# One preparation stage for node norm, edge tables and the first node terms of a two-part graph network

## The chip, the cores and the metric

The kernel runs on one core of one Trainium2 chip. The metric is the device time of one execution in microseconds (us), lower is better. The core has five engines with instruction streams of their own: TensorE (PE; its weight loads are PEld), VectorE (DVE), ScalarE (ACT), GpSimd (POOL) and SyncE (SP), and 16 DMA engines that all issuers share. The engines meet only at semaphores.

## The reference, cut to what matters

There are N = 12500 nodes with 96 features and E = 400000 edges, sorted by their destination. First a two-layer network adds to x, then a gated one:

```
h = max(layernorm(x), 0)
for i in 0, 1:                          # L0
    agg = segment_sum((h @ W0[i] + b0[i])[src], dst)
    h   = concat(h @ W1[i] + b1[i], agg) @ W2[i] + b2[i]
    h   = h / std(h, ddof=1)
x = x + h
h = max(layernorm(x), 0)                # L1
m = gelu(concat(h[src], edge_attr) @ mW1 + mb1) @ mW2 + mb2
s = sigmoid(gelu(concat(h[src], edge_attr) @ gW1 + gb1) @ gW2 + gb2)
x = x + layernorm(h + gelu(concat(h, segment_sum(m*s, dst)) @ uW1 + ub1) @ uW2 + ub2) * ln_g + ln_b
```

## The kernel before

The program is a row of stages; each has its own semaphores, and an all-engine barrier ends it. Within a stage each engine runs an instruction list of its own, and waits on counters.

- `node_norm_first` (lines 186 to 423) reads x in 25 groups of 500 nodes (`GROUPS`, 5 blocks of 100 rows each). Per group: SP loads x (line 251); DVE takes statistics (304, 309); ACT the root (388); DVE reciprocal and shift (313, 316); ACT five relus (394); PE five transposes (413); DVE copies the result from PSUM into the feature-major table `feat` (321). The lists of the engines are skewed against each other in a loop of 5 groups. Beside it the stage loads 31 small weights on ACT's queue, folds weight pairs on PE (420 to 423) into `wa`, `wb` and `wu_sum`, and reduces the destinations of each chunk of 640 edges to a least and a largest node (296, 297), which go through DRAM (`extents`) to all partitions.
- `edge_tables` (from 447) makes the tables that the layers use: the two codes of each edge (`pairs` into `cb`, 582 to 596), whether the edges are sorted (602, 605), source ids turned by PE (`idx_dram`), padded copies `src_pad` and `dst_pad`, and for each of 6400 pairs of nodes (128 x `JC` = 50 targets) the first edge whose destination is not below it. That search runs in five rounds of `JB` = 10 targets per partition: DVE compares the 625 largest nodes of the chunks with the targets (614), sums (619), POOL fetches the chunk of 640 destinations by indirect DMA (555, ten per round), DVE compares (627) and sums (631) those. All rounds use one buffer, `big`. The first edges then go through DRAM to be laid out anew (518 to 528).
- `node_terms(0)` (730 on) makes for the 98 blocks of 128 nodes (`SB`) two products with f32 weights: the neighbour term (`wb`, 768), split into three bf16 parts in `g3` by ACT (794), DVE (822), ACT (800) and DVE (829) and stored as `g_rows`; and the own term (`wa`, 776), copied by ACT (808) and stored as `y_rows`. Five blocks form a batch.
- `first_layer`, `node_terms(1)`, `second_layer` and `gated_pass` follow. `node_terms(1)` is the same code with the weights of the second layer. `gated_pass` issues 3125 gathers on POOL and is the longest stage.

The lines that fix the order around the change:

```python
node_norm_first()
edge_tables()
with ExitStack() as dense:
    g3 = dense.enter_context(nc.sbuf_tensor("g3", [P, SB, Q3], BF16))
    blk = dense.enter_context(nc.sbuf_tensor("blk", [P, 2, SB, DB], BF16))
    node_terms(0, g3)
    first_layer(g3, blk)
```

Of the kernel before, what the change touches and what calls it, by code (L numbers as in the profile page):

```python
# [49 lines left out]
assert NBODY * 6 + 2 == ND and sum(ZRUN) == ZP  # L50
QUAD = 4
# [58 lines left out]
def gnn(nc, x, src, dst_tiles, dst_rows, edge_t, W0T, b0, W1T, b1, W2, b2, mW1, mb1, mW2T, mb2,  # L110
# [3 lines left out]
    with ctx:  # L114
# [15 lines left out]
        wa = sb("wa", [D1, 2, D])  # L130
        wb = sb("wb", [D1, 2, D])
# [23 lines left out]
        e0f_dram = nc.dram_tensor("e0f_dram", (P, JC), F32, kind="Internal").ap()  # L155
        e0f_flat = e0f_dram.rearrange("p c -> (p c)")
# [28 lines left out]
        def node_norm_first():  # L185
            with ExitStack() as own:
                names, slots = semaphores(own)
                def ps(name, shape):
                    return own.enter_context(nc.psum_tensor(name, shape, F32))
                def tmp(name, shape, dt=F32):  # L190
                    return own.enter_context(nc.sbuf_tensor(name, shape, dt))
                w0t = tmp("w0t", [D, 2, D1])
                w1t = tmp("w1t", [D, 2, D1])
                mw2t = tmp("mw2t", [D, D1])
                w2a = tmp("w2a", [D, 2, D])
                w2b = tmp("w2b", [D, 2, D])
                uw1b = tmp("uw1b", [D, D])
                b2r = tmp("b2r", [1, 2, D])
                last_row = tmp("last_row", [1, D1])
                lo = tmp("lo", [BODIES, UNROLL])  # L200
                hi = tmp("hi", [BODIES, UNROLL])
                starts = tmp("starts", [P, NCHUNK])
                window_i = tmp("window_i", [P, WIN], I32)
                widest = tmp("widest", [P, 10])
                widest_i = tmp("widest_i", [P, 2], I32)
                dst_i = tmp("dst_i", [P, NCHUNK * TPC], I32)[:, :]
                dst_c = tmp("dst_c", [BODIES, UNROLL, CE], I32)[:, :, :]
                his = tmp("his", [P, NCHUNK])[:, :]
                start0 = tmp("start0", [1, NCHUNK])
                nodes_i = tmp("nodes_i", [P, BODIES], I32)  # L210
                nodes_f = tmp("nodes_f", [P, BODIES])
                ahead = tmp("ahead", [P, NCHUNK])
                xin = tmp("n0_xin", [NB, 5, BL, D])
                row = tmp("n0_row", [NB, 5, BL, D])
# [1988 lines left out]
```

## Time and profile before

| | |
|---|---|
| median of 3 runs | 7079.78 us (7075.95 to 7084.49) |
| the profiled execution | 7080.23 us, its span 7078.4 us |
| mean granted TensorE clock | 0.689 |
| busy in the span: PE, PEld | 6338.0 us (90%), 5513.3 us (78%) |
| busy in the span: DVE, ACT, POOL | 3789.5 us (54%), 2506.3 us (35%), 4846.0 us (68%) |
| DMA | 1083.22 MB, mean 153 GB/s |

Busy time of PE counts a matmul from its start to its modelled end, so a busy PE need not be PE at its peak. The shares are means over stages with different limits. Durations in the rows come from the one profiled execution.

### The profile page before, as it was taken

Reading aid. Unit: us, or ns where it says so; the run is one execution under the profiler, and the core shown is the slowest. Engines: PE = TensorE matmul, PEld = TensorE weight load, DVE = VectorE, ACT = ScalarE, POOL = GpSimd, SP = SyncE. Lnnn points to the kernel's source line nnn. Section 1 sums busy time; section 2 is a strip of 40 time slices with the busy share of each in tenths; the row PEclk is TensorE's granted clock in tenths of the full one; section 3 lists DMA queues with packets and bytes.
Section 4 is the critical chain, followed back from the end, with each engine's and each line's share of the span. In section 5 each row is a group of like instructions: output and inputs, shape, how many; then the busy total and the mean of one; then the engine's idle time right before and its main releaser. Section 6 shows DMA issues by size and latency. Waiting matters only on the chain.

```text
span 7078.4 us, 137981 instructions
## 1 busy us (share of the span) xinstructions
PE 6338.0 (90%) x37124; PEld 5513.3 (78%) x37125; DVE 3789.5 (54%) x14356; ACT 2506.3 (35%) x4837; POOL 4846.0 (68%) x4914
## 2 busy tenths in 40 slices
PE   2089999999989999979999999999999999999998
PEld 1078888888877777758888888888888888888887
DVE  6648888888622333334555555555555555555554
ACT  3047777777511111112323323323323333323323
POOL 1237777777357777747777777777777777777776
PEclk9569999999889999975555555555555555555555
DMA  4246666666578888853333333333333333333332
GB/s 155 78 154 222 225 225 223 221 219 219 187 263 299 300 301 300 300 176 94 94 94 94 94 94 94 94 95 94 94 95 94 94 94 94 94 94 94 94 94 79
DMA packets 503097, 1083.22 MB, mean 153 GB/s; under 512 B 270630, under 2 KB 362159, under 8 KB 463839
## 3 DMA queue, kind: packets, MB, share of 16 engines
q0 software_dynamic: 210096, 453.88, 23.6%
q1 hardware_dynamic: 219514, 594.77, 22.9%
q10 hardware_dynamic: 73074, 29.50, 1.5%
q8 instruction: 205, 3.36, 0.2%
q14 instruction: 208, 1.70, 0.1%
HBM read 778.76 MB, written 302.16 MB: 153 GB/s over the span
## 4 chain that ended last, share of the span: by engine, by line
POOL 42%; issue 13%; POOLq 0%; DMA 0%; PE 0%; DVE 0%; DVEq 0%; ACT 0%; SPq 0%; ACTq 0%
POOL g_got L1927 42%; POOLq L1923 0%; POOLq L180 0%; DMA g_idx<-idx_dram 0%; PE g_seg L2030 0%; DMA g_got<-rows_p,g_idx 0%; DMA g_x_row<-x_mid 0%; DMA out<-g_row 0%; DVEq L1936 0%; ACT L2054 0%; POOLq L1899 0%; DVE g_sums L1939 0%; SPq L429 0%; DVE g_row L2113 0%; PE g_node L2002 0%
## 5 line engine op out<-in xcount | busy, mean ns | idle before, releaser
L1927 POOL DMA_INDIRECT g_got<-rows_p,g_idx x3125 | 2961.5, 948 | 1020.5 <-issue 1020.5
L2020 PE MATMUL g_edge<-w_edge,g_attr 32*128 32x192 f32 (+2 forms) x7500 | 2360.1, 500 | 30.9 <-DMA g_attr<-in_edge_t 30.9
L2020 PEld LDWEIGHTS g_edge<-w_edge,g_attr 32*128 32x128 f32 x7500 | 2044.8, 327 | 98.2 <-issue 74.7
L2030 PEld LDWEIGHTS g_seg<-g_hot,g_msg 128*97 128x97 f32 x6250 | 1067.1, 280 | 574.9 <-DVE g_sums L1939 345.2
L2120 DVE TENSOR_TENSOR g_got<-g_got,g_edge 128x960 f32<-128x960 f32 x625 | 721.1, 1154 | 1448.8 <-DMA g_got<-rows_p,g_idx 1442.6
L2030 PE MATMUL g_seg<-g_hot,g_msg 128*97 128x32 f32 x6250 | 1142.8, 350 | 268.3 <-DVE g_sums L1939 256.2
L2065 ACT ACTIVATE g_got<-g_got 128x480 f32<-128x480 f32 x625 | 376.6, 603 | 2727.0 <-DVE g_got L2120 2727.0
L926 POOL DMA_INDIRECT a_z_got<-g_rows,a_z_src x816 | 946.5, 1160 | 264.6 <-issue 230.7
L882 ACT ACTIVATE blk<-a_build 128x784 bf16<-128x784 f32 x1184 | 967.4, 824 | 420.4 <-PE a_build L877 416.9
L926 POOL DMA_INDIRECT b_z_got<-g_rows,b_z_src x816 | 774.3, 949 | 438.1 <-issue 217.6
L1277 PE MATMUL a_y<-g,blk 128*128 128x288 bf16 x7252 | 1065.3, 285 | 0.2 <-ACT blk L882 0.2
L1732 PE MATMUL b_y<-g,blk 128*128 128x288 bf16 x7252 | 984.0, 286 | 16.3 <-DMA blk<-blocks_a 16.3
L1732 PEld LDWEIGHTS b_y<-g,blk 128*128 128x128 bf16 x7252 | 709.5, 98 | 195.3 <-issue 16.5
L1277 PEld LDWEIGHTS a_y<-g,blk 128*128 128x128 bf16 x7252 | 693.2, 97 | 127.9 <-issue 0.4
L868 DVE TENSOR_TENSOR a_m_hot<-codes_of,a_codes 128x1568 bf16<-128x1568 bf16 x592 | 576.9, 974 | 178.2 <-PE a_build L877 160.5
L2128 DVE CUSTOM_DVE_ANT_0 g_got<-g_got,gw_row 128x96 f32<-128x96 f32 x3125 | 609.5, 253 | 74.9 <-issue 62.9
L877 PE MATMUL a_build<-a_m_hot,a_b_hot 128*128 128x196 bf16 x4736 | 601.5, 251 | 10.7 <-ACT blk L882 7.6
L877 PEld LDWEIGHTS a_build<-a_m_hot,a_b_hot 128*128 128x128 bf16 x4736 | 433.5, 98 | 69.5 <-issue 21.8
L868 DVE TENSOR_TENSOR a_b_hot<-codes_of,a_codes 128x1024 bf16<-128x1024 bf16 x592 | 405.1, 684 | 0.0
L2068 ACT ACTIVATE g_msg<-g_got 128x480 f32<-128x480 f32 x625 | 366.8, 587 | 0.0
L1602 DVE TENSOR_REDUCE b_y_sum<-b_y 128x96 f32<-128x288 f32 x74 | 33.8, 457 | 556.1 <-PE b_y L1732 453.3
L1939 DVE TENSOR_TENSOR g_sums<-g_sums,g_seg 97x32 f32 x625 | 117.8, 188 | 283.4 <-issue 279.6
(272 smaller groups left out, 4608.4 us busy)
## 6 DMA issues: line engine op xcount, KB each, us to landing
blocks_a<-blk SPq DMA_DIRECT2D x148, 1568.0 KB
blk<-blocks_a SPq DMA_DIRECT2D x148, 1568.0 KB
g_got<-rows_p,g_idx POOLq DMA_INDIRECT x3125
g_attr<-in_edge_t SPq DMA_DIRECT2D x625, 80.0 KB
g_rows<-g SPq DMA_DIRECT2D x38, 360.0 KB
a_z_got<-g_rows,a_z_src POOLq DMA_INDIRECT x816
b_z_got<-g_rows,b_z_src POOLq DMA_INDIRECT x816
y_rows<-t_own SPq DMA_DIRECT2D x38, 240.0 KB
```

The source lines that it names most:

```text
L868: last = dve.tensor_tensor(to, codes_of[:, 0:width, :].unsqueeze(1).broadcast_to(shape), of_codes[:, part, :].rearrange("p (g s) -> p g s" ...
L877: last = pe.matmul(p_to[:, w, 0:WC], b_of[:, g, :, s], m_of[:, g, :, s], start=True, stop=True)
L882: return act.activation(to.rearrange("p a (w c) -> p a w c", c=WD), p_of[:, :, 0:WC].rearrange("p w (a c) -> p a w c", c=WD), ACT.Copy)
L926: return pool.indirect_dma_start(to, None, g_rows, bass.IndirectOffsetOnAxis(of_src[:, t:t + 1], axis=0))\
L1277: m = pe.matmul(p_y[:, v, 0:Q3], blk[:, v, a, :], g3[:, a, :], start=a == 0, stop=a == SB - 1)
L1732: m = pe.matmul(p_y[:, u, 0:Q3], blk[:, u, a, :], g3[:, a, :], start=a == 0, stop=a == SB - 1)
L1927: pool.indirect_dma_start(got[:, k, t * pitch:t * pitch + width], None, table, bass.IndirectOffsetOnAxis(idx[:, at:at + 1], axis=0))\
L2020: i = pe.matmul(p_edge[:, RING3[k], a:b], edge[:, k, t * P:(t + 1) * P], w_edge[:, a - first:b - first], start=True, stop=True)
L2030: i = pe.matmul(p_seg[:, 0:WIN], msg[:, k, t, :], hot[:, k, t, :], start=t == 0, stop=t == TPC - 1)
L2065: act.activation(halves(k)[:, :, 1, :], halves(k)[:, :, 1, :], ACT.Gelu)\
L2120: dve.tensor_tensor(got[:, k, :], got[:, k, :], p_edge[:, RING3[k], 0:TPC * 2 * D], ALU.add)\
L2128: i = dve.tensor_tensor_reduce(out=half, in0=half, in1=gw2_row[:, :], scale=1.0, scalar=0.0, op0=ALU.mult, op1=ALU.add, accum_out=zz[:, k, ...
```

## The change

`node_norm_first`, `edge_tables` and `node_terms(0)` become one stage, `prepare`. Its lists are written out over 34 steps (`last_step`): in step g, PE turns group g-1 and makes the terms of batch g-4; ACT does the root of group g, the relus of g-1, copies group g-2 into `feat` (which DVE did), copies batch g-5 and keeps the middle part of batch g-7; DVE takes the statistics of group g and subtracts for batches g-6 and g-8; SP stores. The edge codes are made in five pieces (`EDGE_AT`), the searched tiles compared in five parts (`FOUND_AT`), and the rest is set at single steps. A batch has four blocks (`TERMS`), and one matmul with 192 moving columns (`wab`) makes both terms of a block; `node_terms(1)` does that too. x has three buffers (`XR`) in place of five.

The first edges are found otherwise: DVE reduces each tile of 128 edges to its largest node, writes three 0/1 tables over the tiles' ends, and 50 bf16 matmuls add them into the number of tiles that end below each target. That is a tile index at once for all 50 targets of a partition; POOL fetches 50 tiles of 128 destinations (in place of 50 chunks of 640), and DVE compares and sums those. The results are turned and spread by PE, not through DRAM.

```diff
+TERMS, TSLOTS, OWN = 4, 4, 3
+XR = 3
...
+EDGE_AT, FOUND_AT, E_AT = (1, 3, 5, 8, 9), (7, 10, 12, 15, 17), 18
...
+                    def x_load(g):
+                        if g >= XR:
+                            sp.wait_ge(row_done, g - XR + 1)
+                        sp.dma_start(xin[:, g % XR, :, :], node_rows(x, g)).then_inc(x_ready[g % XR], 16)
...
+                    def idx_load(b):
+                        if b >= 2:
+                            sp.wait_ge(idx_turned, b - 1)
...
-                        pool.wait_ge(chunk_done, h + 1)
-                        for c in range(JB):
-                            at = h * JB + c
-                            pool.indirect_dma_start(
-                                tall[:, c, :].bitcast(I32), None, chunk_rows,
-                                bass.IndirectOffsetOnAxis(chunk_i[:, at:at + 1], axis=0))\
-                                .then_inc(rows_got, 16)
...
+                        pool.wait_ge(tiles_set, 1)
+                        for c in range(JB * h, JB * (h + 1)):
+                            pool.indirect_dma_start(found[:, c, :].bitcast(I32), None, tile_rows,
+                                                    bass.IndirectOffsetOnAxis(tile_i[:, c:c + 1], axis=0))\
+                                .then_inc(found_in[h], 16)
...
+                        dve.tensor_scalar(ta_i, dst_q[:, s, 0:EP], 1, None, ALU.bitwise_and)
+                        dve.tensor_scalar(tb_i, src_q[:, s, :], 7, None, ALU.arith_shift_right)
+                        settled(dve.tensor_scalar(src_q[:, s, :], src_q[:, s, :], P - 1, None, ALU.bitwise_and))
...
+                    def found_below(h):
...
+                        dve.wait_ge(found_in[h], 16 * JB)
+                        settled(dve.tensor_tensor(found[:, cols, :], found[:, cols, :].bitcast(I32),
+                                                  j_f[:, cols].unsqueeze(2).broadcast_to([P, JB, P]), ALU.is_lt))
+                        settled(dve.tensor_reduce(below[:, cols], found[:, cols, :], AX.X, ALU.add))
...
+                        dve.wait_ge(counted, 1)
+                        settled(dve.tensor_scalar(tile_f[:, :], p_count, float(NT - 1), None, ALU.min))
+                        dve.tensor_copy(tile_i[:, :], tile_f[:, :]).then_inc(tiles_set, 1)
...
-                        dve.tensor_tensor(tall[:, :, 0:NCHUNK],
-                                          his[:, :].unsqueeze(1).broadcast_to([P, JB, NCHUNK]),
-                                          targets.broadcast_to([P, JB, NCHUNK]), ALU.is_lt)\
...
-                        dve.tensor_reduce(below[:, cols], tall[:, :, 0:NCHUNK], AX.X, ALU.add)\
...
-                        dve.tensor_tensor(tall, tall.bitcast(I32),
-                                          targets.broadcast_to([P, JB, CE]), ALU.is_lt)\
...
+                    settled(dve.tensor_reduce(tile_hi[:, :], dst_tiled, AX.X, ALU.max))
...
+                    dve.tensor_tensor(lt_low, low_b[:, :].unsqueeze(2).broadcast_to([BODIES, KT, P]),
+                                      codes_of[0:BODIES, 0:P, 0].unsqueeze(1).broadcast_to([BODIES, KT, P]), ALU.is_lt)\
+                        .then_inc(hots_set, 1)
+                    for to, op in ((eq_high, ALU.is_equal), (lt_high, ALU.is_lt)):
+                        dve.tensor_tensor(to, high_b[:, :].unsqueeze(2).broadcast_to([BODIES, KT, JC]),
...
+                    dve.tensor_reduce(lo[:, :], dst_chunks, AX.X, ALU.min).then_inc(ext_set, 1)
+                    dve.tensor_reduce(hi[:, :], tile_hi[:, :].rearrange("b (u t) -> b u t", u=UNROLL), AX.X, ALU.max)\
...
+                    for g in range(last_step):
+                        if 0 <= g - 8 < batches:
+                            low_of(g - 8)
+                        if g < GROUPS:
+                            statistics(g)
+                        if 0 <= g - 6 < batches:
+                            left_of(g - 6)
+                        if 1 <= g <= GROUPS:
+                            shifts(g - 1)
+                        if 1 <= g < 8:
+                            idx_cast(g - 1)
+                        if g == 0:
+                            tile_index()
+                        if g in EDGE_AT:
+                            edge_piece(EDGE_AT.index(g))
+                        if g in FOUND_AT:
+                            found_below(FOUND_AT.index(g))
+                        if g == 12:
+                            dve.memset(pad, NO_CODE).then_inc(pad_set, 1)
...
+                        if g == 14:
+                            widths()
+                        if g == 16:
+                            left_over()
+                            relative_tiles()
+                        if g == E_AT:
+                            first_edges()
+                        if g == E_AT + 1:
+                            most_edges()
+                        if g == E_AT + 2:
+                            round_counts()
...
+                    def keep(g):
+                        act.wait_ge(turned, g + 1)
+                        act.activation(feat[0:D, g * GN:(g + 1) * GN], p_x[:, g % 2, 0:GN], ACT.Copy).then_inc(feat_done, 1)
...
+                    def copies(b):
+                        act.wait_ge(made, b + 1)
...
+                    for g in range(last_step):
+                        if 0 <= g - 7 < batches:
+                            mid(g - 7)
+                        if g < GROUPS:
+                            root(g)
+                        if 1 <= g <= GROUPS:
+                            relu(g - 1)
+                        if 2 <= g <= GROUPS + 1:
+                            keep(g - 2)
+                        if g == 1:
+                            weights()
+                        if 3 <= g < 10:
+                            idx_keep(g - 3)
+                        if 0 <= g - 5 < batches:
+                            copies(g - 5)
+                    act.wait_ge(w_out, 5)
...
+                    def make(b):
...
+                            pe.wait_ge(ones_done, 1)
                         if b >= 2:
...
+                    pe.wait_ge(hots_set, 3)
+                    for k in range(KT):
+                        pe.matmul(p_count, lt_low[:, k, :], eq_high[:, k, :], start=k == 0, stop=False)
+                    for k in range(KT):
+                        i = pe.matmul(p_count, ones_low[0:BODIES, :], lt_high[:, k, :], start=False, stop=k == KT - 1)
+                    i.then_inc(counted, 1)
+                    for g in range(last_step):
+                        if 1 <= g <= GROUPS:
+                            turn(g - 1)
+                        if g == 1:
+                            weights()
+                        if 0 <= g - 4 < batches:
+                            make(g - 4)
+                        if 2 <= g < 9:
+                            idx_turn(g - 2)
...
+                            pe.wait_ge(left_done, b - TSLOTS + 1)
+                            pe.wait_ge(own_kept, b - TSLOTS + 1)
...
-                                m = pe.matmul(p_g[0:rows, b % 3, i * D:(i + 1) * D],
-                                              feat[:, at:at + rows], wb[:, layer, :], start=True, stop=True)
+                                at = (TERMS * b + i) * P
+                                m = pe.matmul(p_t[0:rows, b % TSLOTS, i // 2, i % 2 * 2 * D:(i % 2 + 1) * 2 * D],
+                                              feat[:, at:at + rows], wab[:, layer, :], start=True, stop=True)
...
-                        if b >= 2:
-                            pe.wait_ge(own_kept, b - 1)
-                        for rows, first, last in pieces(b):
-                            for i in range(first, last):
-                                at = (5 * b + i) * P
-                                m = pe.matmul(p_s[0:rows, b % 2, i * D:(i + 1) * D],
-                                              feat[:, at:at + rows], wa[:, layer, :], start=True, stop=True)
-                        m.then_inc(own_made, 1)
...
-        node_norm_first()
-        edge_tables()
         with ExitStack() as dense:
             g3 = dense.enter_context(nc.sbuf_tensor("g3", [P, SB, Q3], BF16))
+            prepare(g3)
             blk = dense.enter_context(nc.sbuf_tensor("blk", [P, 2, SB, DB], BF16))
-            node_terms(0, g3)
             first_layer(g3, blk)
```

## Rows read from the trace of the kernel before

**Rows 1.** Windows: us, busy of PE, PEld, DVE, ACT, POOL, clock, DMA share, GB/s.

```profile
50.00:100.00 50.00, 19.75 (x93) 13.86 (x91) 40.33 (x208) 31.59 (x93) 1.68 (x6) 1.00 0.21 53
...
100.00:150.00 50.00, 5.77 (x27) 4.74 (x27) 34.22 (x12) 6.56 (x8) 5.96 (x7) 0.98 0.80 285
...
250.00:300.00 50.00, 0.00 (x0) 0.00 (x0) 34.13 (x8) 0.00 (x0) 9.44 (x10) 0.50 0.22 66
...
400.00:450.00 50.00, 44.70 (x211) 44.44 (x210) 13.90 (x25) 18.47 (x38) 0.00 (x0) 0.50 0.52 150
```

**Rows 2.** Timeline at stage seams: start, duration, engine, line, operation [idle before].

```profile
12.62 3.49 DVE L296 TENSOR_REDUCE lo<-dst_c 125x5 f32<-125x3200 int32 x1 [10.30 <-DMA dst_c<-in_dst_rows]
...
92.40 3.42 DVE L373 TENSOR_TENSOR dst_rel<-dst_i,starts 128x3125 f32<-128x3125 int32 x1
...
361.00 2.42 PE L768 MATMUL t_g<-wb,feat 97*128 97x96 f32 x10 [4.08 <-PEq L175]
...
446.88 0.91 SPq L841 DMA_DIRECT2D g_rows<-g  x2
...
450.71 0.18 DVE L1088 COPY z_now<-z_first 128x24 f32<-128x24 f32 x1 [4.53 <-PEq L175]
```

**Rows 3.** Timeline of the last round of the search for first edges.

```profile
302.43 6.67 DVE L614 TENSOR_TENSOR big<-his_e,j_f 128x6250 f32<-128x6250 f32 x1
...
316.49 0.94 POOL L555 DMA_INDIRECT big<-in_dst_rows,chunk_i  x1 [30.97 <-DVE chunk_i L625]
...
331.87 6.83 DVE L627 TENSOR_TENSOR big<-big,j_f 128x6400 f32<-128x6400 int32 x1 [15.66 <-DMA big<-in_dst_rows,chunk_i]
...
338.74 6.82 DVE L631 TENSOR_REDUCE below<-big 128x10 f32<-128x6400 f32 x1
```

**Rows 4.** Timeline of the node norm: first and last transposes, and one group.

```profile
28.33 1.07 PE L413 MATMUL n_pt<-ident,n_row 100*96 100x100 f32 x5 [28.33 <-ACT n_row L394]
...
63.09 0.43 DVE L309 BATCH_NORM_AGGREGATE n_mv<-n_stat 100x2 f32<-100x6 f32 x5
...
63.55 0.30 ACT L388 ACTIVATE n_std<-n_mv,eps_wide 100x5 f32<-100x5 f32 x1 [0.36 <-DVE n_mv L309]
...
63.72 0.90 DVE L304 BATCH_NORM_STATS2 n_stat<-n_xin 100x6 f32<-100x96 f32 x5
...
83.97 1.07 PE L413 MATMUL n_pt<-ident,n_row 100*96 100x100 f32 x5 [0.72 <-ACT n_row L394]
```

**Rows 5.** Groups by line, first 560 us: busy us, mean ns | idle before.

```profile
L555 POOL DMA_INDIRECT big<-in_dst_rows,chunk_i x50 | 47.4, 947 | 182.7 <-DVE chunk_i L625 169.0 <-issue 13.7
...
L394 ACT ACTIVATE n_row<-n_xin,n_shift,n_std 100x96 f32<-100x96 f32 x125 | 47.3, 454 | 0.5 <-DVE n_shift L316 0.3
...
L868 DVE TENSOR_TENSOR a_m_hot<-codes_of,a_codes 128x1568 bf16<-128x1568 bf16 x46 | 44.9, 975 | 16.3 <-PE a_build L877 14.0 <-ACT a_codes L1319 1.5 <-DVE a_z_rel L1096 0.4
...
L822 DVE TENSOR_TENSOR t_left<-t_g,g 128x480 f32<-128x480 f32 (+2 forms) x21 | 13.0, 624 | 60.2 <-ACT g L794 60.2
...
L794 ACT ACTIVATE g<-t_g 128x480 bf16<-128x480 f32 (+2 forms) x21 | 11.3, 544 | 246.8 <-PE t_g L768 246.8
...
L589 DVE SCALAR_TENSOR_TENSOR pairs<-big 128x3125 f32<-128x3125 int32 x1 | 3.4, 3407 | 0.0
...
L582 DVE TENSOR_SCALAR big<-dst_e 128x3125 int32<-128x3125 int32 x1 | 1.8, 1790 | 7.5 <-DMA dst_e<-in_dst_rows 7.5
...
L330 DVE TENSOR_REDUCE widest<-his 128x1 f32<-128x625 f32 x1 | 0.8, 804 | 0.0
```

**Rows 6.** Timeline, second node terms: first and last row of PE.

```profile
1903.28 2.42 PE L768 MATMUL t_g<-wb,feat 97*128 97x96 f32 x10 [1.74 <-PEq L175]
...
1985.60 1.38 PE L776 MATMUL t_s<-wa,feat 97*128 97x96 f32 x6
```

**Rows 7.** Window of 10 us in the second run of the node terms.

```profile
1950.00:1960.00 10.00, 10.00 (x49) 10.00 (x49) 2.67 (x5) 3.84 (x7) 0.00 (x0) 0.50 0.46 134
```

**Rows 8.** Timeline of PE in the gated pass, one chunk of edge products.

```profile
5002.02 3.78 PE L2020 MATMUL g_edge<-w_edge,g_attr 32*128 32x192 f32 x12
```

More of the change, by code:

```diff
@@ new lines, in spread, with terms, fresh @@
+                def spread(t):
+                    return t.rearrange("p (k i) f -> p k i f", i=2) if t.shape[1] == TERMS else t
+                def terms(rows, b, first, last, part):
+                    return spread(g3[0:rows, TERMS * b + first:TERMS * b + last, part * D:(part + 1) * D])
+                def fresh(rows, b, first, last, part):
+                    slot = p_t[0:rows, b % 2, :, 0:4 * D].rearrange("p k (i f) -> p k i f", i=2)
+                    cols = slice(part * D, (part + 1) * D)
+                    return slot[:, :, :, cols] if last - first == TERMS else slot[:, first // 2, first % 2:first % 2 + 1, cols]
@@ new lines, in terms_store @@
+                    def terms_store(b):
+                        sp.wait_ge(low_done, b + 1)
+                        for rows, first, last in pieces(b):
+                            at = (TERMS * b + first) * P
+                            sp.dma_start(g_rows[at:at + (last - first - 1) * P + rows, :]
+                                         .rearrange("(i p) q -> p i q", p=rows),
+                                         g3[0:rows, TERMS * b + first:TERMS * b + last, :]).then_inc(rows_out, 16)
@@ new lines, in left_of @@
+                    def left_of(b):
+                        dve.wait_ge(own_kept, b + 1)
+                        if b >= 2:
+                            dve.wait_ge(low_done, b - 1)
+                        for rows, first, last in pieces(b):
+                            i = dve.tensor_tensor(spread(left[0:rows, b % 2, first:last, :]),
+                                                  fresh(rows, b, first, last, 0), terms(rows, b, first, last, 0),
+                                                  ALU.subtract)
+                        i.then_inc(left_done, 1)
@@ L719, in _, with turn @@
[L719 to L729 removed]
+                    def turn(g):
+                        pe.wait_ge(row_done, g + 1)
+                        if g >= 2:
+                            pe.wait_ge(feat_done, g - 1)
+                        for b in range(BL):
+                            i = pe.transpose(p_x[:, g % 2, b * NB:(b + 1) * NB], row[:, g % XR, b, :], ident[0:NB, 0:NB])
+                        i.then_inc(turned, 1)
@@ new lines, in make @@
+                    def make(b):
+                        pe.wait_ge(feat_done, min(b + 2, GROUPS))
+                        if b == 0:
+                            pe.wait_ge(w_out, 5)
+                            pe.wait_ge(ones_done, 1)
+                        if b >= 2:
+                            pe.wait_ge(left_done, b - 1)
+                        for rows, first, last in pieces(b):
+                            for i in range(first, last):
+                                at = (TERMS * b + i) * P
+                                m = pe.matmul(p_t[0:rows, b % 2, i // 2, i % 2 * 2 * D:(i % 2 + 1) * 2 * D],
+                                              feat[:, at:at + rows], wab[:, 0, :], start=True, stop=True)
+                        m.then_inc(made, 1)
```

1029 lines of the change are left out of this document (511 added, 518 removed).

## The prediction, made before the kernel was run

> **What bounds the kernel now.** I read the busy times over the slices of the span first, then the timeline of the first 560 us, then the windows and the groups by line. The chain of waits ends in the gated pass, where POOL's gathers follow one another; nothing of the change touches that stage or the two layers. So only two places can move: all that lies ahead of the first layer, and the second run of the node terms.
>
> The seams give the first place. The norm ends with the table of relative nodes at 92.40 + 3.42 = 95.8 us, the node terms begin on TensorE at 361.0, and the first layer's first instruction stands at 450.7 [rows 2]. So 96 us of norm, 265 of edge tables, 90 of node terms, one after the other. In each another engine sets the pace, and the rest idles [rows 1]. In the norm a group takes (83.97 - 28.33) / 24 = 2.32 us, of which ScalarE has five relus in 47.3 / 25 = 1.9 and a root in 0.30 [rows 4, 5]: ScalarE is the bound. In the search nobody is busy all the time: a round is a chain of 6.7 + 6.7 us of comparing and summing on VectorE, ten gathers on POOL and their landing (316.5 to 331.9), and 6.8 + 6.8 us on VectorE, all on one buffer, 43 us a round [rows 3]; the 50 gathers [rows 5] make five rounds. In the node terms TensorE is busy nearly throughout, at the lower clock (0.50), with 196 products [rows 1, 6, 7].
>
> **The lead of the new stage.** The first step needs the destinations in the buffer. Before, they were there at 12.6 us beside another transfer of their size [rows 2]; now they are first in SP's list, and I take 11 us (bounds 8 and 13). VectorE then makes two reductions over 3200 elements at 3.49, 7.0 us; the table `lt_low` of 3200 elements, by the two-source row (3.41 for 3125) 3.4 us, by the bf16 row (0.975 for 1568) 2.0; two tables of 1250 elements, 1.4 each at the first rate; eight small steps of about 0.17, 1.3 us [rows 2, 5]. I take the slower rate, since here one operand repeats along the innermost axis. That is 14.5 us. The 50 bf16 matmuls run beside the last reduction; no row has their shape, and between 50 x 0.05 and 50 x 0.25 us (2.5 to 12) they cost nothing up to about 5 us, and at worst 7. Lead: 25.5 us.
>
> **What a step costs.** VectorE, per group: statistics 0.90 + 0.43 and a hand-over, 1.45; reciprocal and shift 0.4; from step 6 and 8 on the two subtractions over 384 elements, 0.55 each, by the 0.66 us of 480 elements [rows 4, 5]. So 1.85 us early, 2.95 later. ScalarE: root 0.3, relus 1.9, the copy into `feat` (500 elements, new on this engine) 0.59, two copies 0.49 each and the middle part 0.5, by the 0.57 us of 480 [rows 4, 5]: 4.3 us, and with the 5% that the norm shows beyond its work (2.32 against 2.2) 4.5. TensorE: five transposes 1.07 us at the full clock and perhaps 1.8 at half; four products of 192 columns at 0.70 (below), 2.8: at most 4.6 us, no longer than ScalarE.
>
> On top, at single steps, VectorE has: five edge pieces, each four one-source operations over 625 elements (0.45, a fifth of 1.79 and a start) and four two-source ones (0.80, as the 625-element reduction), with waits 5.2 us; five comparisons of found tiles, each two operations over 1280 elements at 3.41 / 3125 us per element, 2.95; widths 4.3, their rest and the relative nodes 5.7, first edges and round counts 5.5, padding 0.9, index casts 0.41 [rows 5].
>
> Step g of ScalarE needs VectorE's statistics of step g, and VectorE's subtraction in step g+1 needs ScalarE's copies of step g. So the engines can't drift, and a step takes the longer of the two. The fourteen steps with extra work (1, 3, 5, 7, 8, 9, 10, 12, 14, 15, 16, 17, 19, 20): 22.5 for three early edge pieces, 16.4 for two late ones, 30.3 for the five comparisons, 7.3 and 8.7 for steps 14 and 16, 10.6 for 19 and 20, together 95.8 us. Steps 0, 2, 4 and 6: 13.2. Steps 11, 13, 18 and 21 to 24 at 4.5: 31.5. The last nine steps have no norm: 4.0, two of 2.7 on TensorE, and a short batch handed through four engines, 14 us in all. Sum 154.5.
>
> **Queues.** An index load waits for PE's turn of the batch two before, which waits for ScalarE's copy late in its step; the load's landing comes after that, and VectorE's cast in the next step has it in its way. That ring is about 7 us long: free in the heavy steps, some 2 us in each of steps 2, 4 and 6, 5 us in all. An x load stands in SP's list behind waits for edge pieces, but is issued two steps ahead. POOL's 50 gathers need 50 x 1.25 = 63 us from about 26 us on (0.95 and the idle between, rows 5), so the last lands near 92 us, when its step (17) comes at about 130: hidden, and with a slack of near 40 us. Were it gone, each late us would stand on VectorE. SP no longer waits for ScalarE's 31 weight loads.
>
> Transfers: about 42 MB in 165 us, 255 GB/s. The node terms moved 150 GB/s at a share of 0.52, the edge loads 285 at 0.80 [rows 1], so 290 to 360 GB/s at a full share: enough, but not by much. I add 3 us (bounds 0 and 30). The stores' landing and the barrier stay: 446.9 to 450.7, 3.8 us [rows 2].
>
> The first layer then begins at 25.5 + 154.5 + 5 + 3 + 3.8 = 192 us in place of 450.7: **259 us gained**. Where they come from: the search loses its 67 us of comparing chunk ends and four fifths of its 68 us of comparing destinations [rows 3], its waits for gathers lie under other work, and the three stages lie over each other. The lower bound is VectorE's own work, 74 for 25 groups, 26 for edge pieces, 15 for found tiles and 21 for the rest, 136 us; with the lead, a last batch and the landing 170.
>
> **The second node terms.** 196 products took 1903.28 to 1986.98, 0.427 us each [rows 6], though a product has only 96 columns; its weight load fills the time as well (PEld busy 10.0 of 10 us [rows 7]). Now 98 products have 192 columns. If the load set the pace they would still cost 0.427; if columns did, 0.854. In between lies the nearest row: the gated pass does four products of 192 columns, one of 128 and one of 64 in 3.78 us at this clock [rows 8]; with 0.427 for each of the short ones, (3.78 - 0.85) / 4 = 0.73, and without the tail of the last one less. I take 0.70: 98 x 0.70 = 68.6 us, **15 us gained** (bounds 42 and 0). ScalarE needs 25 x 1.57 = 39 us there and stays hidden.
>
> The clock is the doubtful part. It was granted at 0.50 through this whole stretch although TensorE was busy 10.0 of 10 us [rows 7], and in the gated pass it is the same. The Trainium skill, in "TensorE: Matmul & The Clock Gate", Part 1, has it that "the default state is throttled, and activity releases the throttle". By that rule these products would go at the full clock; the trace does not agree, with 0.50 at a full row of matmuls.
>
> **Sum.** The profiled execution took 7080.2 us, 1.8 beyond its span and 0.4 above the median, which I neglect. 7080.2 - 259 - 15 = **6806 us**.
>
> **Rivals.**
>
> *A, as summed*: 6775 to 6840 us. Chance 0.67.
>
> *B, a step is longer than its busiest engine.* Transfers queue behind the padded copies at steps 11 to 13, or each hand-over costs more than in the norm. For it: four engines, SP's list and three x buffers are one ring, and a DMA share near 0.8 to 0.9. Against: the norm ran such a ring 5% above its bound. At 1.5 us more per step, 34 steps, 51 us: 6857. Chance 0.18.
>
> *C, the clock rises in the second node terms*, as more columns follow each weight load. Then ScalarE's 39 us are the bound there, 29 us less than summed: 6777. For it only that TensorE's columns fill more of the time; against it the 0.50 of both stretches. Chance 0.09. The page named above states the rule by which this would come about.
>
> *D, slower than before.* The engines do not overlap: a step is VectorE's part, then ScalarE's, then TensorE's, then the landing of the next x. VectorE 136, ScalarE 25 x 4.3 and 4, 112, TensorE at 25 x 4.6 and the index turns 122 us, 25 landings at the 3.8 of the last stores, with lead and end 29: 494 us in place of 451, and 15 given back: 7108. It decides from a mean step of (451 + 15 - 29) / 34 = 12.9 us on. The three buffers and the norm's 2.32 us per group speak against it. Chance 0.03.
>
> *E, the counts do not free the search*: the gathers of 128 destinations land late, as those of 640 did (15.4 us a round [rows 3]), and VectorE waits at each of five comparisons. With 40 us of slack the price is at most some 30 us: 6836. Chance 0.03.
>
> **How the numbers follow.** The likeliest case gives the time. The range takes in C and VectorE's bound below (7080 - 281 - 15 = 6784, with the clock 6755, both at once unlikely) and most of B above: 6762 to 6862. A measurement of this kernel tells 0.2%, 14 us, from no change. A, B, C and E are all faster by far more; D is 0.03, of which I give 0.02 to slower and 0.01 to a loss that ends near no change: faster 0.97, same 0.01, slower 0.02.
>
> **What would show it.** The first layer's first instruction between 170 and 215 us; the counts' matmuls ending before 30; POOL's last gather before 100; VectorE busy some 80% of the stage, ScalarE 65%; light steps of 4.5 us between steps 21 and 24, edge steps of 7 to 8; DMA waits on VectorE small; in the second node terms a product every 0.70 us at 0.50, 69 us in all. The prediction is wrong if light steps take 6 us or more, if VectorE waits for x or for found tiles, or if the granted clock in the second node terms is 1.0.

## The result, and the profile after

The changed kernel takes 6811.86 us, median of four executions (6806.80 to 6816.83), against 7079.32 for the kernel before beside it: a ratio of 0.9621, 95% interval 0.9609 to 0.9633, 267 us less. The forecast was 6806, in a range of 6762 to 6862. The total was met, but by two errors of opposite sign, which the trace shows. The profiled execution took 6813.09 us, with a span of 6810.8.

The timeline of the changed kernel, cut to VectorE's rows at the seams (columns as in [rows 2]):

```profile
217.59 0.18 DVE L1248 COPY z_now<-z_first 128x24 f32<-128x24 f32 x1 [7.28 <-PEq L178]
...
1668.50 0.18 DVE L1368 CAST z_idx<-z_now 128x24 int32<-128x24 f32 x1
1724.26 0.18 DVE L1687 COPY z_now<-z_first 128x24 f32<-128x24 f32 x1
```

The first layer begins at 217.6 in place of 450.7 [rows 2]: 233 us gained, not 259. From its last instruction to the second layer's first there are 55.8 us. Before, the same two rows stood 91.9 us apart: 36 gained, not 15.

```profile
1901.54 0.18 DVE L1208 CAST z_idx<-z_now 128x24 int32<-128x24 f32 x1
...
1993.46 0.18 DVE L1527 COPY z_now<-z_first 128x24 f32<-128x24 f32 x1 [0.47 <-issue]
```

233 + 36 is 269, where the two profiled executions differ by 267 us (7080.2 and 6813.1): the first layer keeps its 1451 us, and the stages behind take some 2 us more.

Windows of the new stage and of the second node terms (columns as in [rows 1]):

```profile
0.00:25.00 25.00, 0.00 (x0) 0.01 (x1) 20.85 (x32) 0.01 (x1) 12.74 (x16) 1.00 0.61 166
...
50.00:75.00 25.00, 7.50 (x34) 6.83 (x34) 13.95 (x43) 6.91 (x18) 19.16 (x19) 0.87 0.57 176
...
125.00:150.00 25.00, 11.46 (x42) 9.94 (x42) 15.74 (x65) 11.60 (x30) 0.00 (x0) 0.50 0.96 302
...
175.00:200.00 25.00, 18.86 (x68) 16.06 (x68) 14.83 (x82) 20.91 (x56) 0.00 (x0) 0.50 0.56 152
...
1670.00:1680.00 10.00, 10.00 (x43) 10.00 (x44) 3.44 (x8) 4.99 (x12) 0.00 (x0) 0.70 0.24 70
...
1690.00:1700.00 10.00, 9.40 (x48) 7.63 (x48) 5.98 (x12) 7.54 (x19) 0.00 (x0) 1.00 1.04 292
```

Two stretches stand out. At 50 to 75 us no engine is busy for more than 19.2 of 25 us, and VectorE and ScalarE, which should set the pace, for 14 and 7. At 125 to 150 the DMA share is 0.96. In the second node terms the granted clock, 0.50 before [rows 7], the lower of its two levels, goes to 1.00, the upper. What VectorE and ScalarE waited for until 218 us (us in total, times, longest):

```profile
DVE src_r L574 <- DMA src_r<-in_src: 22.1, 4, 9.5
DVE left L525 <- ACT own L781: 16.3, 11, 3.5
DVE n_stat L504 <- DMA n_xin<-in_x: 13.9, 6, 5.0
...
DVE tile_hi L690 <- DMA tall<-in_dst_rows: 2.3, 1, 2.3
...
ACT idx_t L797 <- DMA idx_dram<-idx_t: 19.4, 3, 9.8
```

The first row is the ring of index loads, for which 5 us were forecast. Its two long waits, 7.4 and 9.5 us, stand ahead of the edge pieces of steps 3 and 5 (VectorE's casts of the second, third and fifth load; between them TensorE's turn of the first and SP's issue of the third):

```profile
41.67 0.41 DVE L574 CAST src_r<-src_r 125x512 f32<-125x512 int32 x1
...
44.75 1.04 PE L864 MATMUL p_m<-ident,src_r 125*128 125x125 f32 x4
...
45.82 0.28 SPq L373 DMA_DIRECT2D src_r<-in_src  x1
...
51.01 0.47 DVE L574 CAST src_r<-src_r 125x512 f32<-125x512 int32 x1 [7.37 <-DMA src_r<-in_src]
51.40 0.47 DVE L542 TENSOR_SCALAR spare<-dst_rel 128x625 int32<-128x625 int32 x1
...
69.54 0.43 DVE L574 CAST src_r<-src_r 125x512 f32<-125x512 int32 x1 [9.54 <-DMA src_r<-in_src]
```

The lead, in the timeline:

```profile
2.95 10.94 DVE L680 CAST codes_of<-tall 128x196 bf16<-128x196 int32 x2 [0.81 <-POOL z_lim_i L477]
2.98 10.62 POOL L479 MEMSET feat<- 1x12632 f32 x1
16.96 3.49 DVE L690 TENSOR_REDUCE tile_hi<-tall 125x25 f32<-125x3200 int32 x1 [2.28 <-DMA tall<-in_dst_rows]
...
27.87 1.20 PE L872 MATMUL p_e<-tall 125*128 125x50 bf16 x25 [27.87 <-DVE tall L701]
28.90 1.22 PE L874 MATMUL p_e<-tall,ones_low 125*128 125x50 bf16 x25
...
31.24 0.90 DVE L504 BATCH_NORM_STATS2 n_stat<-n_xin 100x6 f32<-100x96 f32 x5
```

The destinations are there at 16.96 us, not at 11. The cast of two times 196 elements takes 10.94 us, about as long as GpSimd's fill beside it (10.62).

### The profile page after: what moved, and what is told of

Its sections match the earlier page's. It is cut to its first block, busy times and chain, and to the rows that moved or that the text cites. A ratio compares the mean times of both kernels' runs of the same rounds, so it can differ in the third digit from the quotient of the medians.

```text
span 6810.8 us, 137159 instructions
## 1 busy us (share of the span) xinstructions
PE 6274.4 (92%) x36789; PEld 5441.9 (80%) x36790; DVE 3680.7 (54%) x14391; ACT 2512.3 (37%) x4891; POOL 4840.4 (71%) x4909
## 4 chain that ended last, share of the span: by engine, by line
POOL 43%; issue 14%; POOLq 0%; DMA 0%; PE 0%; DVE 0%; DVEq 0%; ACT 0%; SPq 0%; ACTq 0%
POOL g_got L2087 43%; POOLq L2083 0%; POOLq L183 0%; DMA g_idx<-idx_dram 0%; PE g_seg L2190 0%; DMA g_got<-rows_p,g_idx 0%; DMA g_x_row<-x_mid 0%; DMA out<-g_row 0%; ACT L2214 0%; DVEq L2096 0%; POOLq L2059 0%; DVE g_sums L2099 0%; SPq L193 0%; DVE g_row L2273 0%; PE g_node L2162 0%
```

## The experiments

Each is the changed kernel with one edit, unless it says otherwise. "First layer at" is the start of its first instruction in the profile (217.6 in the changed kernel). `narrow` and `own6` leave all that lies ahead of it as it is, and there it starts at 216.6 and 217.1: a difference of 1 us says nothing. The second node terms, from the end of the first layer to the second layer's first instruction, take 54.6 to 56.1 us in the runs that leave them as changed.

### The second node terms: product, buffers, and the part alone

**narrow**: two products of 96 columns in place of one of 192, in the second node terms.

```diff
-m = pe.matmul(p_t[... i % 2 * 2 * D:(i % 2 + 1) * 2 * D], feat[:, at:at + rows], wab[:, layer, :], ...)
+for h in range(2):
+    m = pe.matmul(p_t[... at_h:at_h + D], feat[:, at:at + rows], wab[:, layer, h * D:(h + 1) * D], ...)
```

> The changed kernel, but the second node terms make each block by two products of 96 columns in place of one of 192; batches of four, buffers and stores stay as changed. Theory (the wide product is what the granted clock rose with): TensorE stays at 0.50 there as in the kernel before, 196 products at 0.43 us, 84 us; from the end of the first layer to the second layer's first instruction 90 us or more in place of 55.8; in all 34 us more than the changed kernel, near 6846. Rival (the batches of four or the four PSUM buffers let it rise, or something ahead of the stage): granted clock 1.00 within the first 15 us again, the stage 56 to 60 us, in all within 5 us of the changed kernel.

6842.96 us (6842.30 to 6852.05), ratio 0.9675 (0.9659 to 0.9691). The stage takes 1665.96 to 1758.47, 92.5 us, and its windows show the old picture:

```profile
1690.00:1700.00 10.00, 10.00 (x48) 10.00 (x48) 2.83 (x7) 3.84 (x9) 0.00 (x0) 0.50 0.51 147
```

The theory holds: with batches, buffers and stores of the changed kernel, the narrow product leaves the clock at 0.50, and the 36 us are gone.

**before_terms**: the kernel before, with the new `node_terms` for both layers and nothing else (`wa` and `wb` become the two halves of `wab`).

> The kernel before with one part of the change alone: both node terms made by one product of 192 columns a block, in batches of four. Theory (the clock rises with the wide products wherever they follow one another): each of the two stages takes 55 to 58 us in place of 90 and 92, 36 us gained on each, near 7007 in all; the rest of the change is then worth 195. Rival (the clock rose in the changed kernel only by what stood ahead of the stage): the first stage, which follows the search in which TensorE did nothing, stays at 0.50 and takes 72 to 80 us, near 7030 in all.

7009.17 us (7006.39 to 7014.82), ratio 0.9909 (0.9892 to 0.9925): 67 us less than the 7075.83 beside it. The first layer comes at 415.3, 35.4 us earlier; the second stage takes 1866.14 to 1920.66, 54.5 us. The first stage follows a search in which TensorE did nothing, and its clock rises all the same (the last row is of the second stage):

```profile
355.00:365.00 10.00, 3.79 (x12) 3.52 (x13) 3.14 (x19) 0.29 (x1) 0.00 (x0) 0.50 0.44 180
365.00:375.00 10.00, 10.00 (x59) 10.00 (x59) 4.64 (x9) 6.65 (x17) 0.00 (x0) 0.93 0.61 167
375.00:385.00 10.00, 8.97 (x49) 7.46 (x49) 6.14 (x12) 7.24 (x18) 0.00 (x0) 1.00 0.96 274
...
1890.00:1900.00 10.00, 8.87 (x35) 8.57 (x34) 5.46 (x11) 7.28 (x18) 0.00 (x0) 0.66 0.94 264
```

It need not stay there: in the second stage it was 0.50 again from 1892 to some 1899 us, after TensorE had idled for 1.13 us, and then 1.00 to the end of the products.

**own6**: six buffers for the own terms there in place of three (`OWN = 6` inside `node_terms`).

> The changed kernel with six buffers in place of three for the own terms in the second node terms alone. Theory (at the full clock the stores are the bound there: 12 MB in 43 us, DMA share 0.91 to 1.04): from the end of the first layer to the second layer's first instruction 54 to 56 us, as the changed kernel's 55.8. Rival (the buffers are: ScalarE waits 11.3 us for own-term stores to free one): that wait falls under 3 us, and the stage takes 46 to 51 us.

6806.49 us (6801.95 to 6809.70). The stage takes 1666.9 to 1721.8, 54.9 us, as in the runs that leave it alone. ScalarE's waits for a free buffer fall from 11.3 to 5.6 us (under 3 was the rival's figure), TensorE's products take 36 us in place of 42, and the stage doesn't shorten. Its DMA share is 1.19 where it was 1.04:

```profile
1690.00:1700.00 10.00, 9.90 (x62) 9.51 (x60) 6.17 (x13) 7.73 (x19) 0.00 (x0) 1.00 1.19 295
```

Both windows move some 295 GB/s (292 in the changed kernel): at the full clock the stores are the bound.

### What the interleaving is worth

**terms_late**: all instructions of the first node terms 22 steps later (`make(g - 4)` becomes `make(g - 26)`, and so on for every engine).

> The changed kernel with one interleaving undone: every instruction of the first node terms 22 steps later, so that the norm and the edge tables run together first and the terms follow alone; search, buffers and products as changed. Theory (the terms lie hidden under the other work, as the forecast has it): the steps without terms save some 1.1 us of VectorE each, the terms then take 25 batches at 1.6 to 2.0 us, and the first layer's first instruction comes at 222 to 238 us in place of 217.6. Rival (steps grow by about what the terms cost alone at the full clock): within 4 us of 217.6.

6822.63 us (6822.36 to 6826.72); first layer at 233.0. The theory holds, and its size is 15.4 us. The terms alone take TensorE 178.9 to 221.2 us. The granted clock is 1.00 in all windows from 0 to 225 here, in the norm without the terms as in the terms without the norm; in the changed kernel, with both together, it is 0.50 from 75 to 200.

**sequential**: the norm also moved, by 21 steps, behind the edge tables (`statistics(g - 21)` and so on; terms 43 steps later).

> The changed kernel with no interleaving: edge tables at steps 0 to 20, then the norm (21 steps later than in the changed kernel), then the first node terms (43 steps later); the new search, its buffers and the wide products stay. Theory (most of the gain ahead of the first layer is the new search, and the interleaving gives 20 to 40 us of 233): the edge tables end near 125 us, the norm takes 58, the terms 45, and the first layer starts at 238 to 258 us. Rival (the interleaving is what pays, as three stages one after the other cost their sum): 270 us or later.

6846.33 us (6845.80 to 6848.31), ratio 0.9671 (0.9655 to 0.9687); first layer at 256.8, the late end of the theory's span. VectorE's edge tables end at 120.6, the turns of the norm go from 125.5 to 204, the terms from 203.7 to 245.3. So all interleaving together is worth 39 us of the 233. Some 22 of these belong not to the order but to the norm, which alone takes 78 us where it took 56 between its first and last turns [rows 4]. Half of the 22 is work: ScalarE now makes the 25 copies into `feat` that VectorE made, and is busy 61.7 us in that stretch against 50.6 before. The other half is waiting: VectorE waits for x, which it did not in that stretch of the kernel before.

```profile
125.50:204.00 78.50, 26.82 (x126) 18.82 (x127) 35.13 (x266) 61.70 (x168) 0.00 (x0) 1.00 0.22 54
...
L768 ACT ACTIVATE feat<-n_pt 96x500 f32<-96x500 f32 x25 | 14.2, 566 | 0.7 <-PE n_pt L832 0.7
...
DVE n_stat L504 <- DMA n_xin<-in_x: 37.2, 22, 3.5
DVE src_r L574 <- DMA src_r<-in_src: 28.6, 4, 8.6
```

In the kernel before:

```profile
28.00:85.00 57.00, 26.63 (x127) 18.66 (x127) 46.85 (x291) 50.60 (x145) 0.00 (x0) 1.00 0.28 72
```

That the three x buffers cause the waits is likely, but no run gave the norm five.

### The waits of the new stage

**idx_deep**: four buffers for the ids in place of two, laid into a part of `g3` that is written later.

```diff
-src_r, idx_t = tmp("src_r", [P - 3, 2, 4, P], I32), tmp("idx_t", [P, 2, 4 * (P - 3)], I32)
+room = g3[:, SB - PB - 29:SB - PB, :].rearrange("p a q -> p (a q)").bitcast(I32)
...
-if b >= 2: sp.wait_ge(idx_turned, b - 1)
+if b >= IB: sp.wait_ge(idx_turned, b - IB + 1)
```

> The changed kernel with four buffers in place of two for the source ids that TensorE turns (both sides: as loaded and as turned), put into a part of g3 that is written only later. Theory (the ring of loads, turns and stores through two buffers cost most of the 26 us by which the stage was longer than summed): VectorE's waits for the loaded ids fall from 22.1 to under 3 us, ScalarE's for the stored ones from 19.4 to under 2, and the first layer's first instruction comes at 196 to 204 us in place of 217.6. Rival (the early steps wait for the same transfers in any case, so another wait takes its place: x, edges or ScalarE's copies): those waits grow by as much, and the first layer starts at 212 us or later.

6793.41 us (6788.59 to 6800.24), ratio 0.9604 (0.9588 to 0.9620); first layer at 201.1, 16.5 us earlier. VectorE's waits for ids fall to 7.6 us, not under 3 (the trace names the tile by its new place, `g`), ScalarE's 19.4 are gone, and those for x stay. What is left of the waits for ids lies in SP's list: the third load, which now has a buffer from the start, is issued at 41.08 and the fifth at 53.89, behind edge loads that wait for the edge pieces of steps 1 and 3.

```profile
DVE n_stat L509 <- DMA n_xin<-in_x: 14.7, 8, 5.0
DVE left L530 <- ACT own L789: 13.3, 10, 2.7
DVE g L579 <- DMA g<-in_src: 7.6, 3, 4.2
```

**pads_pool**: the padded copies issued by GpSimd behind its gathers, not from SP's list at step 12.

> The changed kernel with the padded copies of source and destination ids issued by GpSimd behind its gathers, in place of SP's list at step 12. Theory (x loads stood behind the copies in SP's queue): VectorE's waits for x fall from 13.9 to under 4 us, first layer at 205 to 209 us in place of 217.6. Rival (the DMA engines are full at that time, 0.96 of their time, and serve any queue late): waits for x of 8 us or more, or ScalarE's waits for the own-term stores in their place, first layer at 214 us or later. Second rival: the copies from that queue run on past the last stores and the stage ends later than 220.

6810.23 us (6809.18 to 6811.49); first layer at 214.5. Waits for x are 11.9 us, and `narrow` and `own6`, with the copies in SP's list, have 12.1 and 12.9. The rival holds: another queue moves the crowd (a DMA share of 0.86 and 0.84 in 100 to 150, where it was 0.69 and 0.96) and does not thin it.

**pads_spread**: `idx_deep`, and the copies in ten pieces, one a step from 13 to 22.

```diff
-if g == 12:
-    ... sp.dma_start(to[0:E, :].rearrange("(q e) o -> q (e o)", q=P), of)
+if 13 <= g < 23:
+    ... sp.dma_start(to[0:E, :].rearrange(...)[:, EP * c:EP * c + EP], of[:, EP * c:EP * c + EP])
```

> The kernel with four id buffers (first layer at 201.1 us), and the padded copies in ten pieces, one a step from step 13 to 22, in place of both at step 12. Theory (x loads wait because 6.4 MB of copies fill the engines at once, whatever the queue): VectorE's waits for x fall from 14.7 to under 5 us, no stretch of 25 us has a DMA share over 0.85, first layer at 190 to 195 us. Rival (the pieces only lengthen SP's list, and each step's x load stands behind one): waits for x stay over 9 us, first layer at 199 us or later.

6792.42 us (6785.69 to 6795.19); first layer at 196.0, 5.1 us earlier than with `idx_deep`, with 8.3 us of waits for x. That is between the two; the DMA share is still over 0.85 in two stretches of 25 us (0.94 in 100 to 125, 0.88 in 150 to 175). In the totals the step can't be told from `idx_deep`; it is read from the seams alone.

### The lead

**lead**: GpSimd's fill of the row of ones between its 10th and 11th gather; edge loads issued only when the destinations have landed.

> The changed kernel with two edits in the lead: GpSimd's fill of the row of ones in feat (10.6 us) comes between its 10th and 11th gather in place of ahead of them, and the edge loads are issued only when the destinations have landed. Theory (the destinations land late because the loads behind them share the engines, and VectorE's cast of 128 x 196 took 10.9 us because GpSimd's fill ran beside it): destinations at 12 to 14 us in place of 17.0, that cast under 1 us, first statistics at 26 to 28 us in place of 31.2, and the first layer starts 3 to 5 us earlier, near 213. Rival (a lead gained is lost again at the waits for loaded ids and x): first statistics earlier, but the first layer within 1.5 us of 217.6. Second rival: the cast stays near 10 us, and was not held by the fill.

6817.37 us (6815.52 to 6818.55); first layer at 223.5, 6 us later, which neither side foresaw. The timeline shows why:

```profile
2.96 0.45 DVE L682 CAST codes_of<-tall 128x196 bf16<-128x196 int32 x2 [0.81 <-POOL z_lim_i L478]
...
16.57 3.49 DVE L692 TENSOR_REDUCE tile_hi<-tall 125x25 f32<-125x3200 int32 x1 [12.39 <-DMA tall<-in_dst_rows]
...
50.16 7.31 DVE L576 CAST src_r<-src_r 125x512 f32<-125x512 int32 x1 [6.80 <-DMA src_r<-in_src]
...
46.57 10.62 POOL L482 MEMSET feat<- 1x12632 f32 x1
```

The cast of the lead now takes 0.45 us, so the fill had held it. Moved, the fill holds another cast: one of 0.43 us takes 7.31 and ends when the fill does, at 57.2. And the destinations, with nothing but three x loads behind them on SP's queue, still land at 16.6: what follows on the queue was not the cause. (The edit changed little there: in the changed kernel, too, SP is busy issuing its first edge load from 4.24 to 17.58 us.) From 11 to 13 us, with the load under way, the DMA share is 0.31:

```profile
11.00:12.00 1.00, 0.00 (x0) 0.00 (x0) 0.00 (x0) 0.00 (x0) 0.00 (x0) 1.00 0.31 131
12.00:13.00 1.00, 0.00 (x0) 0.00 (x0) 0.00 (x0) 0.00 (x0) 0.00 (x0) 1.00 0.31 130
```

**lead2**: that load cut after 112 of its 125 rows, and the row of ones filled by two transfers from a tile of ones.

```diff
-sp.dma_start(dst_c, dst_rows...).then_inc(dst_in, 16)
+for b0, b1 in ((0, 112), (112, BODIES)):
+    sp.dma_start(dst_c[b0:b1], dst_rows...[b0:b1]).then_inc(dst_in, 16)
...
-pool.memset(feat[D:D1, :], 1.0).then_inc(ones_done, 1)
+sp.dma_start(feat[D:D1, 0:whole * P].rearrange("o (r c) -> o r c", c=P), ones[0:whole, :]).then_inc(ones_done, 16)
```

> The changed kernel with two edits in the lead: the load of the destinations is cut into its first 112 and its last 13 rows, and the row of ones in feat is filled by two transfers from a tile of ones, behind the edge loads, in place of GpSimd's fill. Theory (one load of 125 rows from SP's queue ran at 130 GB/s with a DMA share of 0.31 to 0.34, so on a third of the engines, because of its row count; and the cast that the fill held for 10.9 us would be late next): destinations down at 8 to 10 us in place of 17.0, the cast of 128 x 196 under 1 us, first statistics at 22 to 25 us in place of 31.2, first layer at 209 to 212 us in place of 217.6. Rival (the load is slow for what runs beside it, the weight loads, or for its queue): destinations at 14 us or later, first layer at 214 us or later. Second rival: the early start is lost at the waits for loaded ids, first layer within 2 us of 217.6 though the statistics begin at 25.

6804.05 us (6799.44 to 6809.75); destinations at 10.88, a little later than the theory has it, first statistics at 25.2, first layer at 210.7. The whole 6 us of the lead come through to the end. Now all the engines carry the load:

```profile
4.00:6.00 2.00, 0.00 (x0) 0.00 (x0) 0.17 (x2) 0.00 (x0) 0.00 (x0) 1.00 1.02 283
6.00:8.00 2.00, 0.00 (x0) 0.00 (x0) 0.00 (x0) 0.00 (x0) 0.00 (x0) 1.00 1.09 248
```

**cut115**: the same, cut after 115 rows.

> The kernel of the two lead edits (destinations down at 10.9 us, first layer at 210.7 us), with the cut of the load after 115 rows in place of 112. Theory (the row count sets on how many engines a load from SP's queue runs: 125 rows are 5 times 25 and ran at a DMA share of 0.31, which is 5 of 16; 112 are 16 times 7; 115 are again 5 times 23): the 115 rows run on 5 engines at some 130 GB/s, the destinations are down at 14 to 16.5 us, first statistics near 30, first layer at 213 to 216 us. Rival (two loads in place of one are what helped, or 125 is one too many for some other reason): destinations down at 10 to 12 us as with the cut after 112.

6813.48 us (6806.35 to 6814.34); destinations at 17.47, later still than the theory has it, first layer at 217.2. Two loads in place of one help nothing, nor does the missing fill by itself; the row count does it:

```profile
10.00:12.00 2.00, 0.00 (x0) 0.00 (x0) 0.00 (x0) 0.00 (x0) 0.00 (x0) 1.00 0.30 124
```

### Together

**best**: `pads_spread` and `lead2` in one kernel.

> Four id buffers, the padded copies in ten pieces, the cut destination load and the row of ones by transfers, together. Theory (the three take different waits away): the first layer at 186 to 191 us in place of 217.6, near 6784 in all, 28 us below the changed kernel. Rival (ScalarE, then the DMA engines, set the pace once the early waits are gone, so that a lead gained is lost later): first layer at 194 to 197 us as with the first two alone, near 6791.

6778.38 us (6777.10 to 6786.11), ratio 0.9581 (0.9568 to 0.9594), against 0.9609 to 0.9633 for the changed kernel. First layer at 190.6, 27 us earlier. The theory holds, at 5.4 us for the lead where it was 6.9 alone. This version beats both kernels.

## Why the prediction came out, step by step

**Ahead of the first layer**, 192 forecast, 217.6 measured. The step that failed is the sizing of waits and transfers; the work was sized well: VectorE is busy for 146 us of the stage, and 14.5 + 136 were summed.

- The work: an edge piece has four operations of 0.48 and four of 0.81, 5.2 us as summed; a comparison of found tiles 1.484 + 1.486, 2.97 against 2.95. The 14.5 us of VectorE in the lead were 14.3. A light step takes 4.04 us (TensorE's turns at 182.69, 186.73 and 190.77), better than 4.5, and ScalarE is its bound as said: busy 8.94 of 10 us (180 to 190), in which TensorE, with 9.17 counted as busy, waits for ScalarE's relus at each step. The counts cost 2.4 us and end at 30.1; the last gather is issued by 101, and nobody waits for it. Four wide products at 0.50 take 2.81 us, the 0.70 each that was read out of [rows 8].
- The landing of the destinations: 17.0 in place of 11, outside my bounds of 8 and 13, and 5.7 us late at the first statistics. I took the landing from [rows 2], but there GpSimd issued that load, with a DMA share of 0.96 beside a second load of its size, and here SP does, and 125 rows from SP's queue use a third of the engines (`lead`, `lead2`, `cut115`). A second term was missing: GpSimd's fill holds VectorE's cast, and the small steps behind it end at 14.7, so that by these rows a landing at 11 alone would have given 2.3 us; `lead2` took both away.
- The index ring: 16.5 us (`idx_deep`) in place of 5, 11.5 too many. I had it free in the heavy steps and 2 us long in each of steps 2, 4 and 6. It is nearly the other way round: 16.9 of the 22.1 us of waits stand in steps 3 and 5, none in steps 2 and 4, 3.2 in step 6 and 2.0 in step 7. In a heavy step the edge piece comes behind the cast in VectorE's list, so its work can't cover the wait. And the ring's links stand in lists: the third load is issued at 45.82, when TensorE's turn of the first ids has ended; these had been cast by 35.1, but the turn came at 44.75, behind the transposes of step 2. The landing takes 5 us more. From 73 us on a second half of the ring comes in, which I left out: the turned ids have two buffers as well, and ScalarE waits 19.4 us for their stores. The edit deepened both halves at once, so the runs don't part them.
- Transfers: 5 us come back when the copies are spread, with 8.3 us of waits for x left; 3 were forecast, with a bound of 30. Right in kind, near in size.
- The end of the stage: 7.3 us from VectorE's last instruction to the first layer, where 3.8 were taken over. SP then has five stores of the last four batches to issue, in 3.2 us.

5.7, 11.5, 2 and 3.5 make 22.7 of the 25.6 us missed. Light steps better by 0.46 lie on the other side, so some 6 us stay unassigned. The 7.6 us of waits for ids that are left in `idx_deep` may be part of them; no run shows it.

**Second node terms.** Rival C came true, which I had given 0.09. The wide product takes 0.70 us at 0.50 as forecast, and 0.39 (8 records in 1.57) at 1.00. The step that failed is that the clock would stay. `narrow` and `before_terms` tie the rise to the wide product in three stages where the terms run by themselves; the rows do not say why. The page "TensorE: Matmul & The Clock Gate", Part 1, of the Trainium skill says that activity releases the throttle; the wide products agree with it, but in `narrow` a TensorE busy 10.0 of 10 us stays at 0.50, which that sentence does not cover. C's 44 us of gain became 36, as the stores and not ScalarE's 39 us are the bound (`own6`).

**The other rivals.** B's mechanism, transfers behind the padded copies, was there, with 5 us in place of 51. D and E did not come. My account of where the gain comes from named the search and the overlap in one breath. Measured, the overlap is worth 39 us and the wide products 35 in the first stage; by subtraction, and not by an experiment of its own, 159 are left to the new search and edge tables, net of the 22 that the norm alone lost (`sequential`).

**In sum**, the gain was 26 us smaller than forecast in one place and 21 larger in the other: the total was right by luck. The landing fell outside its bounds, and the ring had been given none. Two of the signs that I had named for a wrong prediction came: VectorE waits for x (13.9 us), and the clock in the second node terms is 1.00. The first layer's start lies outside its 170 to 215 us as well. The total alone shows none of this.

## What to carry to other kernels

When a load changes its queue, its old landing time no longer holds: look at its row count and at the DMA share while it runs. Price a ring through two buffers by what stands ahead of each link in its engine's list, and look at whether the work that should cover the wait comes before or behind it; give it more buffers before doing anything subtler. When stages are merged, measure the parts alone too: here a better algorithm and a wider product gave five sixths of what looked like overlap.

## What the runs showed of the hardware

**Rows of a load and engines.** Loads of 125 and 115 rows from SP's queue ran at a DMA share of 0.31 and 0.30, which is 5 of 16 engines, at 130 and 124 GB/s; cut as 112 and 13 rows the share was 1.0. The Trainium skill, "DMA: Bandwidth & Descriptors", in "Why a DMA increments its semaphore by 16 and not by 1", says that a transfer runs on the largest number of engines up to 16 that divides the slowest dimension on both of its sides. The trace agrees: 5 divides 125 and 115, 16 divides 112.

**VectorE's cast beside GpSimd's fill.** Two casts of 128 x 196 took 10.94 us beside a fill of 10.62 and 0.45 without it; one of 125 x 512 took 7.31 in place of 0.43. In both cases they ended within 0.3 us of the fill. The Trainium skill, "SBUF — State Buffer", in "Who interferes with whom", says that casts in their fast mode and GpSimd share a pair of ports, which one instruction holds to its end; the trace agrees, for a GpSimd operation on a single partition too.

**The granted clock** rose to 1.00 in the node terms with 192 columns a product, both runs of them in `before_terms` among these, and stayed at 0.50 in `narrow` with 96, though TensorE was busy 10.0 of 10 us in both. The gated pass, which has four products of 192 columns among shorter ones [rows 8], stays at 0.50 in every kernel. So do the same wide products in the first stage of the changed kernel, where they alternate with the norm's transposes (0.50 from 75 to 200 us), while the norm without them in `terms_late` keeps 1.00. What tells these apart was not tried.
